# Keeping transposed tiles of A in HBM for the later layers of a four-layer graph kernel

### What does this kernel compute?

```python
h = relu(layernorm(x)); x = x + gcn(h, adj, W0, b0)        # layer 0: D^-1/2 (A+I) D^-1/2 (h W0) + b0, relu
h = relu(layernorm(x)); x = x + attention(h, adj, ...)     # layer 1: softmax(leaky(A*(f1+f2)) masked by A) h
h = relu(layernorm(x)); x = x + gcn2(h, adj, W2)           # layer 2: (D^-1/2 (A+I) D^-1/2 h) W2, relu
h = relu(layernorm(x)); x = x + hyperbolic(h, adj, ...)    # layer 3: log map, A @ ., exp map, Mobius products
```

### What does the change do?

`at_d` is a new internal tensor in HBM of A's size. In layer 0, for the 144 tiles on and above the diagonal, ScalarE copies each transposed tile from `TP` back over its own place in the ring slot (`keep_at0`, after `lo`, two steps behind its own `hi`), SyncE stores the quarter to `at_d` and reloads the slot once the store has landed. In layer 2 the 112 tiles below the diagonal are loaded from `adj`, transposed, split, copied back and stored; the other 144 are loaded from `at_d`, and ScalarE and VectorE split them straight from the ring, without TensorE. Layer 3 loads all 256 from `at_d`. The first two blocks of layer 3 are mixed: 24 tiles of each, then the last quarter of each. All steps of layers 2 and 3 are now one list `WORK`, which each engine's `gcn_passes` walks through (below TensorE's and ScalarE's). A few smaller things go with it: x is normed in place (no `xw`, no `keep_x`), the diagonal's features are read in place (no `stage`), the GpSimd chains lose the one-column `idle` operations, and some step offsets move.

```diff
-TURN_H, EMBED_H, TAKE_PQ2, LOGS2, DOT2, TANH2, MOBIUS2, LOGS2B, LATE2 = 18, 20, 22, 21, 24, 28, 33, 39, 49
-TAKE_PQ3, TANH3, W3, LOGS3, TANH3B, MOBIUS3 = 6, 11, 22, 15, 33, 39
+TURN_H, EMBED_H, TAKE_PQ2, LOGS2, DOT2, TANH2, MOBIUS2, LOGS2B, LATE2 = 18, 20, 22, 21, 24, 29, 35, 47, 54
+LOGS2B_LAST, LATE2_LAST = 42, 50
+TAKE_PQ3, TANH3, W3, LOGS3, TANH3B, MOBIUS3 = 6, 11, 25, 15, 34, 41
...
+SEQ = ([(1, s, c) for s in range(BLOCKS) for c in range(QUARTERS)]
+       + [(2, s, c) for s in range(2) for c in range(QUARTERS - 1)] + [(2, s, QUARTERS - 1) for s in range(2)]
+       + [(2, s, c) for s in range(2, BLOCKS) for c in range(QUARTERS)])
+def natural_columns(p, s, c):
+    return min(max(R4 * s - QT * c, 0), QT) if p == 1 else 0
+WORK = [(p, s, QT * c + i, q, i < natural_columns(p, s, c)) for q, (p, s, c) in enumerate(SEQ) for i in range(QT)]
...
+BASE = []
+for _g in range(2 * BLOCKS):
+    BASE.append(LAST_OF[(_g // BLOCKS + 1, _g % BLOCKS)] + 1)
+    if _g > BLOCKS:
+        BASE[_g] = max(BASE[_g], BASE[_g - 1] + 28)
...
+            def store0(n):
+                b, c = UNITS0[n]
+                first = max(b * ROWS - c * QCOLS, 0)
+                sp.wait_ge(at_kept, unit_end[n] - RUN_START[BELOW])
+                sp.dma_start(at_d[b, c, :, :, first:QCOLS], quarter[n % QUARTERS][:, :, first:QCOLS])\
+                  .then_inc(at_stored[n % QUARTERS], 16)
...
-                    sp.wait_ge(turned, unit_end[n - QUARTERS])
+                    store0(n - QUARTERS)
+                    sp.wait_ge(at_stored[slot], 16 * (n // QUARTERS))
...
+            def slot_free(q):
+                p, s, c = SEQ[q]
+                low = natural_columns(p, s, c)
+                if low:
+                    sp.wait_ge(at_kept, ABOVE + NATURAL_BEFORE[q * QT + low])
+                    sp.dma_start(at_d[s, c, :, :, 0:low * P], quarter[q % QUARTERS][:, :, 0:low * P])\
+                      .then_inc(at_stored[q % QUARTERS], 16)
+                    sp.wait_ge(at_stored[q % QUARTERS], 16 * STORED_AFTER[q])
+                if low < QT:
+                    sp.wait_ge(lo_done, STEPS + (q + 1) * QT)
...
+            def gcn_passes():
+                for n in range(len(WORK) + POST_STEPS):
+                    if n < len(WORK) and WORK[n][4]:
+                        turn(n)
+                    if 0 <= n - LAG < len(WORK):
+                        product(n - LAG)
+                    for g in range(2 * BLOCKS):
+                        stages(g, n - BASE[g])
...
+            def keep_at0(k):
...
+                act.wait_ge(lo_done, k + 1)
+                act.activation(quarter[slot][:, :, j % QT * P:(j % QT + 1) * P],
+                               TP[k % BUFS][:, :].rearrange("p (r m) -> p r m", r=R4), ACT.Copy).then_inc(at_kept, 1)
...
+            def split_hi(n):
+                _, _, j, q, natural = WORK[n]
+                if natural:
+                    act.wait_ge(turned, STEPS + NATURAL_BEFORE[n] + 1)
+                    src = TP[NATURAL_BEFORE[n] % BUFS][:, :].rearrange("p (r m) -> p r m", r=R4)
+                else:
+                    if j % QT == 0 or WORK[n - 1][4]:
+                        act.wait_ge(adj_in[q % QUARTERS], 16 * IN_AFTER[q])
+                    src = unit_of(n)
...
+            def gcn_passes():
+                for n in range(len(WORK) + POST_STEPS):
+                    if n < len(WORK):
+                        split_hi(n)
+                    if 0 <= n - AT_LAG < len(WORK) and WORK[n - AT_LAG][4]:
+                        keep_at(n - AT_LAG)
...
-                def ts(self, out, a, s1, s2, op0, op1=ALU.bypass):
-                    idle()
```

More of the change, by code:

```diff
@@ L65 @@
     POST0.append(max(RUN_START[BELOW + _o + 1] - RUN_START[BELOW] + LAG + 4, POST0[-1] + POST0_STEPS if POST0 else 0))
+ABOVE = STEPS - RUN_START[BELOW]
+SEQ = ([(1, s, c) for s in range(BLOCKS) for c in range(QUARTERS)]
[4 more added lines that the diff above has]
+WORK = [(p, s, QT * c + i, q, i < natural_columns(p, s, c)) for q, (p, s, c) in enumerate(SEQ) for i in range(QT)]
+NATURAL_BEFORE = list(itertools.accumulate((int(u[4]) for u in WORK), initial=0))
+LAST_OF = {(p, s): n for n, (p, s, _, _, _) in enumerate(WORK)}
+BASE = []
[3 more added lines that the diff above has]
+        BASE[_g] = max(BASE[_g], BASE[_g - 1] + 28)
+POST_STEPS = 2 * TILES
 GROUPS = TILES // R4
@@ L227, in build @@
         turned = sem("turned")
+        at_kept = sem("at_kept")
+        at_stored = [sem(f"at_stored{i}") for i in range(4)]
         hi_done = sem("hi_done")
@@ L274, in build @@
         stored = sem("stored")
+        at_d = nc.dram_tensor("at_scratch", (BLOCKS, QUARTERS, P, R4, QCOLS), F32, kind="Internal").ap()
         block = ctx.enter_context(nc.Block())
         ROWTILE_USES = BLOCKS + L0_USES
-        QUARTER_USES = [None,
-                        [ROWTILE_USES + TILES // 2] * 2 + [ROWTILE_USES] * 2,
-                        [ROWTILE_USES + BLOCKS + TILES // 2] * 2 + [ROWTILE_USES + BLOCKS] * 2]
+        uses = [ROWTILE_USES + TILES // 2] * 2 + [ROWTILE_USES] * 2
+        IN_AFTER = []
+        for q, (p, s, c) in enumerate(SEQ):
+            uses[q % QUARTERS] += 2 if 0 < natural_columns(p, s, c) < QT else 1
+            IN_AFTER.append(uses[q % QUARTERS])
+        uses = [L0_USES] * QUARTERS
+        STORED_AFTER = []
+        for q, (p, s, c) in enumerate(SEQ):
+            uses[q % QUARTERS] += 1 if natural_columns(p, s, c) else 0
+            STORED_AFTER.append(uses[q % QUARTERS])
         SUMS_DMAS, CONST_DMAS = 5, 8
-        PER2 = 63
-        PER3 = 47
+        PER2 = 58
+        PER3 = 42
         def tiles_of(t, s):
@@ L349, in load @@
                              .rearrange("(r p) m -> p r m", p=P)).then_inc(adj_in[c], 16)
[L351 to L360, removed]
             def quarter_used(s, c):
@@ L401, in _ @@
             for e in range(2):
-                sp.wait_ge(turned, unit_end[len(UNITS0) - QUARTERS + e])
+                store0(len(UNITS0) - QUARTERS + e)
+                sp.wait_ge(at_stored[e], 16 * L0_USES)
                 sp.dma_start(ring[:, e, :], adj_d[e * P:(e + 1) * P, :]).then_inc(adj_in[e], 16)
+            for e in range(2, QUARTERS):
+                store0(len(UNITS0) - QUARTERS + e)
             for u in range(1, TILES // 2):
@@ L414, in after_layer1 @@
                     sp.wait_ge(et_turned, ESTEPS - GROUPS * (4 - c))
-            load_pass(STEPS, after_layer1)
-            load_pass(2 * STEPS, lambda c: sp.wait_ge(turned, 2 * STEPS - TILES + QT * (c + 1)))
+            def slot_free(q):
[8 more added lines that the diff above has]
+                    sp.wait_ge(lo_done, STEPS + (q + 1) * QT)
+            for q, (p, s, c) in enumerate(SEQ):
+                if q < QUARTERS:
+                    after_layer1(q)
+                else:
+                    slot_free(q - QUARTERS)
+                low = natural_columns(p, s, c)
+                if low:
+                    sp.dma_start(quarter[q % QUARTERS][:, :, 0:low * P],
+                                 adj_d[s * ROWS:(s + 1) * ROWS, c * QCOLS:c * QCOLS + low * P]
+                                 .rearrange("(r p) m -> p r m", p=P)).then_inc(adj_in[q % QUARTERS], 16)
+                if low < QT:
+                    sp.dma_start(quarter[q % QUARTERS][:, :, low * P:QCOLS], at_d[s, c, :, :, low * P:QCOLS])\
+                      .then_inc(adj_in[q % QUARTERS], 16)
             out_v = out_d.rearrange("(t p) f -> p t f", p=P)
@@ L454, in _, with turn, product @@
                 mm.then_inc(f_done, 1)
[L456 to L459, removed]
+            def turn(n):
+                _, _, j, q, _ = WORK[n]
+                i, m = j % QT, NATURAL_BEFORE[n]
+                if i == 0:
+                    pe.wait_ge(adj_in[q % QUARTERS], 16 * IN_AFTER[q])
+                if m >= BUFS:
+                    pe.wait_ge(at_kept, ABOVE + m - BUFS + 1)
                 for r in range(R4):
-                    mm = pe.transpose(TP[j % BUFS][:, r * P:(r + 1) * P],
-                                      quarter[c][:, r, (j % QT) * P:(j % QT + 1) * P], idf[:, :])
+                    mm = pe.transpose(TP[m % BUFS][:, r * P:(r + 1) * P],
+                                      quarter[q % QUARTERS][:, r, i * P:(i + 1) * P], idf[:, :])
                 mm.then_inc(turned, 1)
-            def product(p, s, e, j, first_block):
+            def product(n):
+                p, s, j, _, _ = WORK[n]
+                e = s % 2
                 y_hi, y_lo = FEATURES[p]
-                if first_block and j % R4 == 0:
+                if s == 0 and j % R4 == 0:
                     pe.wait_ge(y_ready, p * BLOCKS + j // R4 + 1)
                 if j == 0:
-                    if p == 1 and first_block:
+                    if p == 1 and s < 2:
                         pe.wait_ge(l1_taken, BLOCKS - 1 + e)
@@ L473, in product @@
                         pe.wait_ge(oT_ready, s + (p * BLOCKS - 1))
-                pe.wait_ge(lo_done, s * TILES + (p * STEPS + j + 1))
```

(141 more changed lines are left out.)

110 lines of the change are left out of this document (43 added, 67 removed).

### Where does the old version spend its time?

How to read it: one execution, slowest core, us unless ns; L and a number is a source line. 1 busy time by engine, 2 the same in 40 slices (tenths; PEclk the granted TensorE clock), 3 DMA queues, 4 the chain that set the end, 5 groups by cost and what they waited for, 6 DMA issues and landing times.

```text
span 1553.3 us, 24666 instructions
## 1 busy us (share of the span) xinstructions
PE 1364.2 (88%) x8966; PEld 1174.1 (76%) x8966; DVE 1194.8 (77%) x2041; ACT 1025.4 (66%) x1836; POOL 435.8 (28%) x1303
## 2 busy tenths in 40 slices
PE   5368998999849989989998999999999499999990
PEld 3257776888749888888888888888888388888880
DVE  4889995787699999999995667777776456666662
ACT  3467775444559989988995566666666456666661
POOL 0101002000000111011101036666666635555446
PEclk9679999999959999999999999999999899999995
DMA  9999875565344444444445455555555445555520
GB/s 333 395 371 369 309 264 193 199 241 195 128 150 176 163 163 163 163 163 163 163 163 218 163 217 205 188 204 217 217 196 191 156 159 221 218 217 217 219 94 14
DMA packets 77274, 316.81 MB, mean 204 GB/s; under 512 B 3296, under 2 KB 12640, under 8 KB 73056
## 3 DMA queue, kind: packets, MB, share of 16 engines
q1 hardware_dynamic: 76432, 315.11, 54.5%
q10 hardware_dynamic: 720, 0.13, 0.0%
HBM read 313.13 MB, written 2.10 MB: 203 GB/s over the span
## 4 chain that ended last, share of the span: by engine, by line
PE 44%; DVE 29%; POOL 16%; issue 4%; DMA 3%; SPq 2%; ACT 2%; POOLq 0%; ACTq 0%
PE TP L461 9%; PE TP L562 7%; PE OT L482 5%; DVE ring L1240 5%; PE OT L483 5%; PE OT L484 5%; DVE ring L1230 5%; DVE R L1236 4%; POOL ps L1358 4%; PE OT L585 4%; PE OT L587 3%; PE OT L586 3%; DMA ring<-in_adj_dram 3%; POOL spare L1296 2%; DVE e_beside L1240 2%
## 5 line engine op out<-in xcount | busy, mean ns | idle before, releaser
L1050 DVE TENSOR_TENSOR lo<-TP,hi 128x512 fp32r<-128x512 f32 x512 | 349.3, 688 | 184.9 <-ACT hi L741 181.7
L741 ACT ACTIVATE hi<-TP 128x512 fp32r<-128x512 f32 x512 | 301.9, 596 | 214.2 <-PE TP L461 213.7
L623 PE MATMUL OT<-H,ET 128*128 128x128 f32 x2048 | 288.7, 285 | 38.9 <-ACT ET L870 37.8
L461 PEld LDWEIGHTS TP<-idf,ring 128*128 128x128 f32 x2048 | 255.6, 140 | 67.8 <-issue 0.2
L461 PE MATMUL TP<-idf,ring 128*128 128x128 f32 x2048 | 306.5, 272 | 0.0
L623 PEld LDWEIGHTS OT<-H,ET 128*128 128x128 f32 x2048 | 255.4, 196 | 62.3 <-ACT ET L870 58.4
L702 ACT ACTIVATE hi<-TP 128x512 fp32r<-128x512 f32 x256 | 151.6, 598 | 145.8 <-PE TP L562 140.1
L1006 DVE TENSOR_TENSOR lo<-TP,hi 128x512 fp32r<-128x512 f32 x256 | 172.4, 686 | 63.9 <-ACT hi L702 60.6
L562 PEld LDWEIGHTS TP<-idf,ring 128*128 128x128 f32 x1024 | 132.8, 146 | 59.4 <-DMA ring<-in_adj_dram 17.3
L562 PE MATMUL TP<-idf,ring 128*128 128x128 f32 x1024 | 158.8, 280 | 21.3 <-DMA ring<-in_adj_dram 21.2
L870 ACT ACTIVATE ET<-TP 128x512 f32<-128x512 f32 x256 | 143.2, 624 | 14.1 <-PE TP L608 14.0
(11 more groups left out here) (187 smaller groups left out, 2541.6 us busy)
## 6 DMA issues: line engine op xcount, KB each, us to landing
ring<-in_adj_dram SPq DMA_DIRECT2D x144, 2048.0 KB, 8.6
ring<-in_adj_dram SPq DMA_DIRECT2D x4, 1024.0 KB, 5.5
H<-in_L_gnn_inlayer_dram SPq DMA_DIRECT2D x2, 1024.0 KB, 8.1
e_beside<-in_L_gnn_inlayer_dram SPq DMA_DIRECT2D x2, 1024.0 KB, 13.3
out_dram<-X SPq DMA_DIRECT2D x8, 256.0 KB, 6.9
W<-in_L_gnn_W_dram ACTq DMA_DIRECT2D x1, 128.0 KB, 3.8
W<-in_L_gnn_W_dram SPq DMA_DIRECT2D x1, 64.0 KB, 12.4
W<-in_L_gnn_weight_dram SPq DMA_DIRECT2D x1, 64.0 KB, 11.6
```

The source lines that it names most:

```text
L461: mm = pe.transpose(TP[j % BUFS][:, r * P:(r + 1) * P], quarter[c][:, r, (j % QT) * P:(j % QT + 1) * P], idf[:, :])
L623: mm = pe.matmul(OT[i // R4][:, r * P:(r + 1) * P], ET[:, g % BUFS, k, :], H[:, g * R4 + k, :], start=(g == 0 and k == 0), stop=(g == GROU ...
L741: act.activation(hi[:, j % BUFS, :], TP[j % BUFS][:, :], ACT.Copy).then_inc(hi_done, 1)
L1050: dve.tensor_tensor(lo[:, j % BUFS, :], TP[j % BUFS][:, :], hi[:, j % BUFS, :].bitcast(F32), ALU.subtract).then_inc(lo_done, 1)
```

### How long did it take before?

| what | us |
|---|---|
| median of 3 runs | 1557.74 |
| the profiled execution, its own time | 1555.12 |
| its span in the trace | 1553.3 |
| PE busy | 1364.2 (88%) |
| DVE busy | 1194.8 (77%) |
| ACT busy | 1025.4 (66%) |
| POOL busy | 435.8 (28%) |
| moved by DMA | 316.81 MB, mean 204 GB/s |
| layer 0's steps on and above the diagonal | from 229 to 418 |
| layer 1 | from 418 to 858 |
| layer 2's steps | from 858 to 1186 |
| layer 3's steps | from 1187 to 1514 |
| the tail after them | from 1514 to 1553 |

### What was predicted before the run?

TensorE was taken to bound layers 2 and 3 before, ScalarE layer 2 after. Sum: 1557.7 - 97 (layer 3) - 28 (layer 2) + 18 (layer 0) - 5 (layer 1, tail) = 1446 us, 8 in 10 between 1408 and 1492.

### Did it help?

Slower: a run takes 2.8% more time than it did.

The kernel after takes 1601.6 us (median of 4 runs, 1598.64 to 1604.43) against 1558.3 us before in the same comparison: ratio 1.0276, 95% interval 1.0256 to 1.0297. It is 2.8% slower; 1446 us was forecast.

What follows compares the result with a forecast made beforehand.

Steps and rivals of the forecast that it cites:

- the one that priced layer 0's stores by their bytes alone: Layer 0, upper tiles: 75 MB in and out at some 365 GB/s at most need about 207 us.
- the one that took layers 2 and 3 to be bound by TensorE, VectorE and ScalarE: Layer 3: TensorE 214, VectorE 213, ScalarE 204 us of work; layer 2: TensorE 273, VectorE below 237, ScalarE 273, the bound.
- Layer 0 was put at +18 us: Layer 0, upper tiles: 144 more ScalarE copies and 38 MB of stores, the last falling into layer 1, add 18 us.
- a store's landing before each reload: Layer 0, upper tiles: each store must land before its reload, named beside the 207 us for 75 MB, without its own time.
- ScalarE's copies in layer 0 would fit: Layer 0, upper tiles: 144 more copies take ScalarE from 96 to 182 of 189 us.
- TensorE's clock: Layer 3, in the way to a slower kernel: TensorE's clock falls with its busy share, so layer 3 gains nothing.
- Layer 3 was put at -97 us: Layer 3: all 256 steps lose their transposes, 0.36 us each, and most of the 21.3 us wait is hidden: together -97 us.
- The 21.3 us wait for the last block's features: Layer 3: mixing the first two blocks hides most of TensorE's 21.3 us wait.
- all three meet near 214; with waits between them 225 to 230: Layer 3: TensorE, VectorE and ScalarE each have about 214 us of work; with waits the layer takes 225 to 230 us.
- Layer 2 was put at -28 us: Layer 2: TensorE falls 52 us to 273; 112 more copies make ScalarE the bound; 300 us expected, -28.
- Layer 1 and the tail were put at -5 us: Layer 1 and the tail: in-place norming and shorter GpSimd chains save 5 us.
- The way to a slower kernel: Layers 2 and 3 become one handshake with GpSimd's chain, layer 3 gains nothing, stores cost layer 0 40 us: 1575; slower 0.04.

### Why was the prediction wrong?

The main cause of the slower time is in layer 0, the only stage that became much longer. SyncE issues each store between two reloads: a reload waits until its slot's store has landed, and the next store is issued only behind that reload. So one store is under way at a time, SyncE stood 200 us in 16 such waits, and layer 0 took 73 us longer. With the stores left out and ScalarE's copies kept, layer 0 ended at 417.3 us, against 490.4 after and 417.8 before. With the same bytes stored but issued by ScalarE as soon as a quarter was ready, it ended at 439.9 us, and the whole change took 1538.33 us, 1.1% less than the kernel before.

The forecast of 1446 us was 156 us too low, and the larger part of that is a gain that did not come: layer 3 missed its forecast by 71 us and layer 2 by 31, beside layer 0's 55. Two steps of the forecast failed: the one that priced layer 0's stores by their bytes alone, and the one that took layers 2 and 3 to be bound by TensorE, VectorE and ScalarE and left GpSimd's chain of small operations without a price.

Point by point:

- **Layer 0 was put at +18 us; it is +73.** The forecast priced the stores by bandwidth, 75 MB at 365 GB/s, and named "a store's landing before each reload" without a price. Bandwidth was about right: with stores issued from ScalarE the stretch of the upper tiles took 213 us at 339 GB/s, where 207 were forecast. The place of the stores in SyncE's program was worth 50 us more: 13.7 us from one reload to the next, where eight steps took some 10.5 us before (189 us for 144 steps). That edit issues the stores earlier and on a second queue; which of the two it takes was not tried.
- **ScalarE's copies in layer 0 would fit: right.** ScalarE had 167 us of work in a stretch of 191 (182 of 189 were forecast) and no time was lost.
- **TensorE's clock.** The granted clock fell from 0.98 to 0.87 of 2.4 GHz in layer 0's upper tiles, where TensorE now waits for the ring, and from 0.97 to 0.90 in layer 3. It came back with edits that touch no work of TensorE: to 0.94 in layer 0 with the stores from ScalarE, to 0.99 in layer 3 with `lo` read from PSUM. So it follows the waits here and does not start them: TensorE had 205.69 us of work in 262 even so. TensorE's work in layer 3 fell from 305.19 us by 69 us at a clock of 0.90, and by 82 us (to 222.72) at 0.99; the forecast took away 92.
- **Layer 3 was put at -97 us; it is -26.** The 21.3 us wait for the last block's features did vanish, by mixing the first two blocks. That is nearly all that layer 3 gained: a step took 1.19 us before (38.0 us for the 32 steps from block to block) and 1.19 us after (33.4 us for the 28 steps that now lie between blocks). The forecast's step "all three meet near 214; with waits between them 225 to 230" looked at TensorE, VectorE and ScalarE and left out GpSimd. Once VectorE's subtraction reads both its operands from SBUF, GpSimd's small operations beside it take longer (one group 530 ns a piece against 226), and ScalarE, which takes results of that chain at three places of each block, stands there: 9.4 us of the 33.4 that pass from block to block. With one operand taken from PSUM (stale data) and nothing else changed, these waits were 4.2 us of 28.1 (VectorE, which one of them goes through, no longer waited for GpSimd), a step took 1.00 us, and layer 3 took 259 us instead of 301.
- The Trainium skill, in SBUF — State Buffer, section "Who interferes with whom", says that "A DVE instruction with two SBUF inputs contends with a GpSimd instruction that reads SBUF". The run with one operand from PSUM agrees: VectorE's subtraction stayed at 687 ns, GpSimd's group went from 530 back to 224 ns.
- **What is left of layer 3**, 259 us against some 230 forecast, is not the slowed GpSimd. ScalarE's work in a block's 28 steps is 22.7 us, and it still waits 4.2 us of the 28.1 for GpSimd at its old speed. Leaving 12 small operations out of each block's chain, with `lo` read from SBUF, won 20 us of layer 3 where a plain serial chain would have given 40 to 52: two of ScalarE's three waits depend on operations that were still there, and did not change. How much moving the step offsets would give was not tried, nor blocks 32 steps apart instead of 28.
- **Layer 2 was put at -28 us; it is +3.** The forecast took ScalarE's copies as the bound. They cost some 10 us (322.6 against 312.8 without them), and issuing the stores from SyncE 7 more (329.9 against 322.4 from ScalarE). The larger part is again GpSimd's chain: with 12 small operations left out of each of a block's two log maps, layer 2 took 308.6 us, although copies and stores were all there. TensorE was busy 38 us less (286.48 against 324.80), and nothing of it showed.
- **Layer 1 and the tail were put at -5 us; they are -6.** Right.
- **The way to a slower kernel** that the forecast named was 1575 us, by a long handshake with GpSimd's chain, an unchanged layer 3 and 40 us in layer 0. Its terms do not add up to 1575: they give 1565 us with the forecast's gain in layer 2, and 1593 without it. It named both places, but gave a slower kernel a chance of 0.04, too low, since neither the landing of the stores nor GpSimd's chain had a price in the sum. Layers 0 and 2 came out worse than in it, layer 3 better.

Taken together: with the stores from ScalarE and layer 3's operand from PSUM, the kernel takes 1492.76 us, 109 us below the kernel after. So these two explain what was lost between the forecast and the result but for 47 us, which lie in layer 3 (254.5 us against some 230 forecast) and in layer 2 (322.5 against some 299). Of the two only the first is a kernel that one could use; the second reads stale data.

### What carries over to other kernels?

A buffer that is stored before it is reloaded needs its store issued when it is ready, not when the engine that also waits for landings and issues the reloads gets to it. "Store, wait for the landing, reload" in one engine's program lets each store start only after the one before has landed; the DMA engines, 0.75 busy so and 0.90 busy otherwise, then stand idle in between, and a price by bytes alone misses it. When work is taken off the bounding engine, price every other engine that each block passes through by its hand-offs, and ask how long an engine that works in order will stand at each of them. Compare the pace by step and not by block when a change also moves the blocks: 33.4 us against 38.0 looked like a gain and was none. And when an operand moves from PSUM to SBUF, look who else reads SBUF: VectorE's own time does not show the cost.

### What was not expected of the hardware?

- A 2 MB store to HBM took 14.3 us (median) from issue to landing when issued right behind a reload, and a 2 MB load from `adj` 9.6 us; issued from ScalarE's queue the store's median was 10.6 us, and in layer 0's upper tiles loads and stores together moved 339 GB/s at a DMA share of 0.90.
- VectorE's 128x512 subtraction takes the same 686 to 688 ns with the second operand in PSUM or in SBUF, but in the second case GpSimd's 128x4 operations beside it take 285 ns against 206 for one group, 530 against 226 for another, and 1298 against 1037 for a power. ScalarE's copy from the ring was slightly longer than from PSUM (622 against 596 ns).
